# A transformer tower on one core: first part and attention in one block, the last group's products inside the attention's first steps

### What does this kernel compute?

```python
# x: (32, 4, 128, 256) fp32: 32 batches of 128 tokens in 4 views
base, others = x[:, 0], x[:, 1:]
dots = einsum('bsf,bntf->bnst', base, others)
sim = dots / norm(base) / norm(others)
aligned = einsum('bnst,bntf->bnsf', sim, others)
h = concat([base, aligned]) @ W.T + b                 # (32, 128, 256)
n = layernorm(h)
Q, K, V = n @ Wq + bq, n @ Wk + bk, n @ Wv + bv       # 16 heads of 16, one K and V for all
h = h + softmax(Q K^T / 4) V @ Wo + bo                # within each batch of 128 tokens
n = layernorm(h)
gate = softmax(n @ Wg + bg); e = argmax(gate)         # 8 experts, one for each token
h = h + gate[e] * (silu(n @ W1[e] + b1[e]) @ W2[e] + b2[e])
```

### What was edited?

The first and second blocks become one block with no barrier between them. The first part's loop ends at `t = B`; what is left of it (transposes of the last batch, the tiles of group 7, their terms and stores) stands in the first steps of the attention's loops, with waits of its own on tiles and banks that both use. Three further pieces move: the transpose of `b1` goes from the end of the first part to ahead of its first product, POOL takes the low terms behind the layer norm instead of ahead of it, and the tiles that outlive the first part (`terms`, `xnT_hi`, ...) are kept apart from those that the attention's tiles lie on.

```diff
@@ sync
-                for b in range(2, B + GROUP + 7):
+                for b in range(2, B + 3):
...
-                for n in range(2 * TILES):
-                    sp.wait_ge(terms_stored[n], 16 * TERMS * GROUPS2 // 2)
+                sp.wait_ge(mix_ready, B)
+                for n in range(CHUNKS):
+                    load_part(sp, 1, n)
+                for t in range(B + LAG2 + 1):
+                    if (at := tile_at(t + B + 3 - 6)) and at[1] < TILES:
+                        store_terms(*at)
...
@@ gpsimd
+                    layer_norm(b)
+                    gp.tensor_tensor(hb_all[:, b, :], h[b % 2][:, :], wo_bias[:, :], ALU.add).then_inc(hb_done, 1)
                     if (at := tile_at(b)) and at[1] < TILES:
                         terms_low(*at)
-                    layer_norm(b)
-                    gp.tensor_tensor(hb_all[:, b, :], h[b % 2][:, :], wo_bias[:, :], ALU.add).then_inc(hb_done, 1)
...
+                gp.wait_ge(mix_ready, B)
+                gp.wait_ge(hb_done, B)
+                gp.wait_ge(low_done, TILES * (GROUPS2 - 1))
                 for n in range(NQ):
                     gp.memset(kT[n][SROWS:SROWS + MPARTS, :], 1.0).then_inc(part2_const, 1)
...
@@ tensor
                 pe.wait_ge(gp_setup, 9)
-                for t in range(B + GROUP + 1):
+                pe.wait_ge(b1_loaded, 16)
+                nc.tensor.transpose(base_ps[:, 0:NE * HC], b1_in[:, :], ident[0:NE * HC, 0:NE * HC]).then_inc(b1_ready, 1)
+                for t in range(B + 1):
...
                 pe.wait_ge(part2_const, NQ)
...
                 for t in range(B + LAG2 + 1):
+                    if t == 0:
+                        xn_transposes(B - 1)
+                        pe.wait_ge(v_done, GROUPS2 - 1)
+                    if at := tile_at(t + B + 1):
+                        if at[1] < TILES:
+                            qkv_tile(*at)
+                        else:
+                            v_transposes(at[0])
                     if 0 <= t - 3 < B:
                         scores_T(0, t - 3)
...
@@ vector
                 for t in range(B + LAG2 + 1):
+                    if t == 0:
+                        xnT_low(B - 1)
+                    if (at := tile_at(t + B)) and at[1] == TILES:
+                        v_copy(at[0])
+                    if (at := tile_at(t + B + 1)) and at[1] < TILES:
+                        terms_rest(*at)
...
```

More of the change, by code:

```diff
@@ L155, in load_part @@
             if n == 0:
+                for m in range(TILES):
+                    sp.wait_ge(terms_stored[g % 2 * TILES + m], 16 * TERMS * (g // 2 + 1))
                 sp.dma_start(kT[k][0:SROWS, :], k_terms[g]).then_inc(group_loaded[k], 16)
@@ L158, in load_part @@
             sp.dma_start(qT[k][0:SROWS, heads, :], q_terms[g, :, heads, :]).then_inc(group_loaded[k], 16)
+        norms2 = [sbf(f"norms2{k}", [P, NV]) for k in range(2)]
+        inv_norm = [sbf(f"inv_norm{k}", [P, NV]) for k in range(4)]
+        bn = sbf("bn", [P, 6])
+        mean_var = [sbf(f"mean_var{k}", [P, 2]) for k in range(2)]
+        ln_scale = sbf("ln_scale", [P, 2])
+        xn = [sbf(f"xn{k}", [P, E]) for k in range(2)]
+        xnT_hi = [sbf(f"xnT_hi{k}", [P, KC, GW], fp32r) for k in range(2)]
+        xnT_lo = [sbf(f"xnT_lo{k}", [P, KC, GW], fp32r) for k in range(2)]
+        qkv_w_hi, qkv_w_lo = sbf("qkv_w_hi", [P, KC, TILES * P], fp32r), sbf("qkv_w_lo", [P, KC, TILES * P], fp32r)
+        rest = [sbf(f"rest{k}", [P, GW]) for k in range(2)]
+        terms = [sbf(f"terms{k}", [P, 3, GW], bf16) for k in range(2 * TILES)]
+        vT = sbf("vT", [DK, GW])
         part1 = ExitStack()
@@ L162, in sb1 @@
             return part1.enter_context(nc.sbuf_tensor(name, shape, dt))
+        moving_hi = [sb1(f"moving_hi{k}", [P, KC, 9, P], fp32r) for k in range(2)]
+        moving_lo = [sb1(f"moving_lo{k}", [P, KC, 9, P], fp32r) for k in range(2)]
+        xT_hi = [sb1(f"xT_hi{k}", [P, NO, KC, P], fp32r) for k in range(2)]
+        xT_lo = [sb1(f"xT_lo{k}", [P, NO, KC, P], fp32r) for k in range(2)]
+        dots_hi = [sb1(f"dots_hi{k}", [P, NO, 3 * P], fp32r) for k in range(2)]
+        dots_lo = [sb1(f"dots_lo{k}", [P, NO, 3 * P], fp32r) for k in range(2)]
         xin = [sb1(f"xin{k}", [P, NV, F]) for k in range(2)]
         xT_in = [sb1(f"xT_in{k}", [P, NV, KC, P]) for k in range(2)]
[L165 to L170, removed]
         base = [sb1(f"base{k}", [P, E]) for k in range(2)]
         h = [sb1(f"h{k}", [P, E]) for k in range(2)]
[L173 to L182, removed]
         qkv_w = hb_all[:, B - NV * KC - TILES:B - NV * KC, :].rearrange("p a e -> p (a e)").rearrange("p (c n) -> p c n", c=KC)
@@ L208, in tower, with sb2 @@
         base_ps, mix_ps = bank[2], bank[3]
+        part1.close()
+        part2 = ExitStack()
+        def sb2(name, shape, dt=fp32):
+            return [part2.enter_context(nc.sbuf_tensor(f"{name}{k}", shape, dt)) for k in range(2)]
+        qT += [part2.enter_context(nc.sbuf_tensor(f"qT{k}", [SROWS + MPARTS, HEADS, GW], bf16)) for k in range(1, NQ)]
+        kT += [part2.enter_context(nc.sbuf_tensor(f"kT{k}", [SROWS + MPARTS, GW], bf16)) for k in range(1, NQ)]
+        neg_max = sb2("neg_max", [P, HEADS])
+        max_parts = sb2("max_parts", [P, MPARTS, HEADS], bf16)
+        max_T = sb2("max_T", [MPARTS * HEADS, P], bf16)
+        probs = sb2("probs", [P, HEADS, P])
+        pvT = sb2("pvT", [P, HB, P])
+        inv_sum = sb2("inv_sum", [P, HEADS])
+        context = sb2("context", [P, HEADS, DK])
+        contextT = sb2("contextT", [P, KC, P])
+        row = sb2("row", [P, 2, E])
+        bn2 = sb2("bn2_", [P, 6])
+        mv2 = sb2("mv2_", [P, 2])
+        ln2 = sb2("ln2_", [P, 2])
+        xn2T = sb2("xn2T", [P, KC, P])
+        s_ready, max_done, sT_ready, exp_done = ([sem(f"{name}{half}") for half in range(2)]
+                                                 for name in ("s_ready", "max_done", "sT_ready", "exp_done"))
+        max1_done, max_parts_ready = sem("max1_done"), sem("max_parts_ready")
+        maxT_ready, maxT_copied = sem("maxT_ready"), sem("maxT_copied")
+        max_rows = [sem(f"max_rows{k}") for k in range(2)]
+        pv_ready, pvT_copied, pv_back, inv_sum_ready, context_ready = (
+            sem("pv_ready"), sem("pvT_copied"), sem("pv_back"), sem("inv_sum_ready"), sem("context_ready"))
+        ctxT_ready, ctxT_copied, attn_ready, h2_ready = sem("ctxT_ready"), sem("ctxT_copied"), sem("attn_ready"), sem("h2_ready")
+        bn2_done, stats2_ready, ln2_chain, xn2_ready = sem("bn2_done"), sem("stats2_ready"), sem("ln2_chain"), sem("xn2_ready")
+        row_stored = [sem(f"row_stored{k}") for k in range(2)]
+        xn2T_ready, xn2T_copied, gate_ready, gate_stored = sem("xn2T_ready"), sem("xn2T_copied"), sem("gate_ready"), sem("gate_stored")
+        part2_const = sem("part2_const")
+        HH = HEADS // 2
+        pv_ps, back_ps, attn_ps, small_ps = bank[0], bank[1], bank[2], bank[3]
+        turn_ps = pv_ps
+        turn_bf = pv_ps[:, :].bitcast(bf16)
+        LAG2 = 9
         with nc.Block() as block:
@@ L247, in _ @@
                     if b == B:
[L248 to L249 removed]
                         for n in range(CHUNKS):
                             load_part(sp, 0, n)
[L252 to L253 removed]
+                sp.wait_ge(mix_ready, B)
[4 more added lines that the diff above has]
+                        store_terms(*at)
+                    g, n = divmod(t + 5, GROUP)
+                    if 2 <= g < GROUPS2:
+                        if g >= NQ:
+                            sp.wait_ge(sT_ready[1], GROUP * (g - NQ + 1))
+                        load_part(sp, g, n)
+                    if 0 <= t - 7 < B:
+                        b, k = t - 7, (t - 7) % 2
+                        sp.wait_ge(h2_ready, b + 1)
+                        sp.dma_start(residual_rows[b * P:(b + 1) * P, :], row[k][:, 1, :]).then_inc(row_stored[k], 16)
+                        sp.wait_ge(xn2_ready, b + 1)
+                        sp.dma_start(normed_rows[b * P:(b + 1) * P, :], row[k][:, 0, :]).then_inc(row_stored[k], 16)
             @block.gpsimd
@@ new lines, in _, with split_max @@
+                gp.wait_ge(hb_done, B)
+                gp.wait_ge(low_done, TILES * (GROUPS2 - 1))
+                for n in range(NQ):
+                    gp.memset(kT[n][SROWS:SROWS + MPARTS, :], 1.0).then_inc(part2_const, 1)
+                def split_max(b):
+                    k = b % 2
+                    for half in range(2):
+                        gp.wait_ge(max_done[half], b + 1)
+                    wait(gp, maxT_ready, b - 1)
+                    gp.tensor_copy(max_parts[k][:, 0, :], neg_max[k][:, :]).then_inc(max1_done, 1)
+                    gp.wait_ge(max1_done, b + 1)
+                    gp.tensor_tensor(max_parts[k][:, 1, :], neg_max[k][:, :], max_parts[k][:, 0, :],
+                                     ALU.subtract).then_inc(max_parts_ready, 1)
@@ new lines, in send_max, with layer_norm2 @@
+                def send_max(b):
```

(182 more changed lines are left out.)

248 lines of the change are left out of this document (15 added, 233 removed).

### What did one profiled run look like?

How to read it: one execution, slowest core, us unless ns; L and a number is a source line. 1 busy time by engine, 2 the same in 40 slices (tenths; PEclk the granted TensorE clock), 3 DMA queues, 4 the chain that set the end, 5 groups by cost and what they waited for, 6 DMA issues and landing times. The chain is left out here.

```text
span 800.5 us, 15730 instructions
## 1 busy us (share of the span) xinstructions
PE 685.9 (86%) x5071; PEld 600.5 (75%) x5071; DVE 564.9 (71%) x1080; ACT 510.8 (64%) x1030; POOL 481.1 (60%) x748
## 2 busy tenths in 40 slices
PE   3899999999972699999999435999899989979985
PEld 2888998889862346666665334999898989979985
DVE  4678888888842367777774584888777868758863
ACT  6687877787621256666666214787676867758762
POOL 4468777877742135445554356577676667776774
PEclk9899999999985599999999656999999999989998
DMA  7555777677836325444311165676666767757610
GB/s 261 192 174 176 230 237 217 214 216 238 222 82 157 96 67 140 134 124 131 110 56 55 46 217 173 204 233 226 214 195 213 220 191 240 233 172 231 200 51 2
DMA packets 80562, 135.89 MB, mean 170 GB/s; under 512 B 10817, under 2 KB 59424, under 8 KB 80480
## 3 DMA queue, kind: packets, MB, share of 16 engines
q1 hardware_dynamic: 72416, 121.04, 48.9%
q0 software_dynamic: 7920, 13.44, 5.3%
q10 hardware_dynamic: 144, 0.39, 0.2%
HBM read 112.24 MB, written 27.79 MB: 175 GB/s over the span
## 5 line engine op out<-in xcount | busy, mean ns | idle before, releaser
L863 DVE TENSOR_REDUCE neg_max<-wide 128x8 f32<-128x1024 f32 x64 | 78.0, 1224 | 59.6 <-PE wide L713 55.5
L135 DVE TENSOR_TENSOR w_lo<-w_in,w_hi 128x512 fp32r<-128x512 f32 x138 | 118.7, 862 | 0.0
L1168 ACT ACTIVATE hidden<-wide,b_cols 128x256 f32<-128x256 f32 x184 | 76.9, 469 | 50.2 <-PE wide L141 48.1
L139 PE MATMUL bank<-w_hi,hidden_hi 128*128 128x256 f32 x368 | 106.9, 291 | 0.0
L139 PE MATMUL wide<-slotT_hi,w_hi 128*128 128x256 f32 x368 | 104.4, 284 | 1.4 <-DVE slotT_lo L135 1.4
L140 PE MATMUL bank<-w_lo,hidden_hi 128*128 128x256 f32 x368 | 105.0, 285 | 0.0
L141 PE MATMUL bank<-w_hi,hidden_lo 128*128 128x256 f32 x368 | 105.0, 285 | 0.0
L140 PE MATMUL wide<-slotT_lo,w_hi 128*128 128x256 f32 x368 | 104.2, 283 | 0.0
L141 PE MATMUL wide<-slotT_hi,w_lo 128*128 128x256 f32 x368 | 104.1, 283 | 0.0
L816 ACT ACTIVATE probs<-wide 128x1024 f32<-128x1024 f32 x64 | 65.4, 1023 | 37.1 <-PE wide L724 37.0
L456 ACT ACTIVATE dots_hi<-wide,inv_norm 128x384 fp32r<-128x384 f32 x96 | 55.8, 582 | 46.9 <-PE wide L141 41.7
(11 more groups left out here) (200 smaller groups left out, 1993.2 us busy)
## 6 DMA issues: line engine op xcount, KB each, us to landing
w_in<-in_L_ffn_W SPq DMA_DIRECT2D x46, 1024.0 KB, 5.2
xT_in<-in_xT SPq DMA_DIRECT2D x32, 512.0 KB, 4.0
xin<-in_x SPq DMA_DIRECT2D x32, 512.0 KB, 3.7
q_terms<-terms SPq DMA_DIRECT2D x96, 128.0 KB, 3.0
qT<-q_terms SPq DMA_DIRECT2D x32, 384.0 KB, 4.0
residual_rows<-row SPq DMA_DIRECT2D x32, 128.0 KB, 2.3
normed_rows<-row SPq DMA_DIRECT2D x32, 128.0 KB, 1.7
b_rows<-in_L_ffn_b SPq DMA_DIRECT2D x23, 128.0 KB, 5.0
```

The source lines that it names most:

```text
L135: return nc.vector.tensor_tensor(dst, src, hi_part.bitcast(fp32), ALU.subtract)
L139: nc.tensor.matmul(acc, a_hi, b_hi, start=first, stop=False)
L863: nc.vector.tensor_reduce(out=neg_max[b % 2][:, half * HH:(half + 1) * HH], in_=wide[:, 2 * half:2 * half + 2, :].rearrange("p a (h s) -> ...
L1168: last = nc.scalar.activation(hidden[:, c, :], wide[:, p, (c % 2) * SLOT_TOKENS:(c % 2 + 1) * SLOT_TOKENS], ACT.Silu, bias=b1_cols[k][:, c ...
```

### How long did it take before?

| what | value |
|---|---|
| median of 3 runs | 805.67 us (803.89 to 805.88) |
| profiled execution, its own time | 802.23 us |
| profiled execution, span | 800.5 us |
| busy share PE, PEld, DVE, ACT, POOL | 86%, 75%, 71%, 64%, 60% |

### Faster or slower?

Faster: a run takes 1.0% less time than it did.

The changed kernel takes 793.88 us (median of 4 runs, 791.42 to 799.15) against 804.78 us before (4 runs): a ratio of 0.9897, with a 95% interval of 0.9855 to 0.9940. It is faster by about 1%. Its profiled execution took 794.99 us, with a span of 793.2 us.

A forecast was written before the change was run, and what follows sets the result against it. At the border between first part and attention, the prediction took nothing to be bound by an engine's work: PE waits. Border 15, low terms 4, less 3 for `b1`, gave 16 us gained: 789.5 us, range 782 to 798.

The forecast's parts named there:

- The border: Between first part and attention: scores 16 us earlier, some 5 us of tiles added, 4 us given back; about 15 us gained.
- the first scores 16 us earlier: At the border: scores need only the first tile, at most 4.7 us, so start at about 237.5 or 239 us.
- 5 us for two tiles inside the attention's steps: Attention's first steps: two tiles add some 5 us, most of it on the way to the first transposed scores.
- 4 for a shorter wait on the maxima's transfer: Ahead of the transposed scores: the transfer waits 4 us less, since the next group's loads start earlier.
- the forecast's way to a slower time: Interleaved tiles keep the clock at half level some 40 us longer, costing about 20 us: 810 us; chance of slower 0.07.
- The low terms behind the layer norm: First part: moving them shortens the chain to the normalised rows, for which PE loses 7.9 us; 4 us gained.
- The wait for `b1` at the start: Start of first part: PE waits for `b1` until about 16.9 us, much of it hidden by later waits; 3 us lost.

### Why was the prediction right, and where a step of it failed?

**The main cause.** The kernel is faster because TensorE no longer waits, between the first part and the attention, until the last stores of query and key terms have landed. From the last row `h` of the first part to the first exponential of the attention it took 41.92 us before (41.43 in a second profile) and takes 25.93 after (25.95 in a second): 16.0 us less. To single the wait out, the one block was kept and the last group's three tiles put in a row ahead of the attention: this stretch took 27.69 us and the kernel 795.56. With the same order, and TensorE made to wait for the landed stores ahead of its first scores, it took 37.18 and 806.02. So the wait for the stores is worth 9.5 of the 16.0 us and 10.5 us of the time. The kernel with the wait takes about as long as the one before (ratio 1.0029, interval 0.9998 to 1.0059), although its border is still 4.7 us shorter: 2.9 us of that are lost in the first part by the move of the low terms, told below.

Those 4.7 us are the transfer of the maxima that the transposed scores need: it was waited for 6.95 us behind the barrier and 1.57 with the wait alone, where on the other hand the first scores start 0.6 us later behind `h`. The barrier itself cost little beyond the landing that it waited for. From the end of the last store's issue to the first scores it took 3.76 us before, of which 1.5 are POOL's fill of ones behind the barrier, and 1.95 with the wait alone.

**The border, forecast at 15 us.** Right in size, though not in all of its parts. The forecast had the first scores 16 us earlier: one tile of at most 4.7 us instead of three tiles, their stores and the barrier, less 1 to 2 us for POOL's fill of ones, which now stands ahead of the last transposes. Relative to the last `h` the scores came 15.6 us earlier (26.68 to 11.05 us). But two errors cancelled there. The first product came 8.3 us behind `h` instead of 4.8, so 3.5 us later, of which 1.0 goes back to POOL's last low term, which the change moved ahead of the fill (7.35 us with this move undone); and the tile took 2.7 us.

The forecast then added 5 us for two tiles inside the attention's steps and gave back 4 for a shorter wait on the maxima's transfer. The stretch from first to transposed scores went from 14.17 to 13.81 us, with that wait 3.7 us shorter (6.95 to 3.25), so the two terms nearly cancel, as forecast. Another 2.1 us came later, between the first exponential and the last logits (181.81 to 179.66 us). That the half clock would last longer was the forecast's way to a slower time; instead the granted clock was 0.74 to 0.78 from 240 to 270 us and 1.00 from 270, where it had been 0.59 and then 0.50 until 280. That these 2.1 us are the clock's was not tried by itself.

**The tiles' place inside the steps** mattered little. With the three tiles run in a row ahead of the attention, still without the wait for stores, the first exponential came 1.7 us later, and 0.6 us of it was left at the last logits; the medians are 3.2 us apart (795.56 and 792.41).

**The low terms behind the layer norm, forecast at 4 us gained: this step failed, in its sign.** Three bf16 terms are made of each query and key tile, and POOL makes the lowest. The prediction read 7.9 us of PE waiting for normalised rows in the first part and took it that this work of POOL ahead of the layer norm (1.16 us a tile) was in that chain. In the changed kernel the wait from 30 to 229 us grew, and with the move undone it was 7.6 again:

```profile
PE bank L468 <- POOL xn L361: 11.7, 16, 1.0
```

The waits of POOL from 60 to 220 us tell why nothing was gained, first of the kernel before:

```profile
POOL terms L306 <- DVE terms L563: 22.2, 18, 2.4
...
POOL ln_scale L291 <- DVE mean_var L530: 4.7, 6, 0.8
```

and of the kernel after:

```profile
POOL ln_scale L352 <- DVE mean_var L807: 23.0, 17, 1.7
```

POOL was ahead of VectorE in both: without the low terms in front, it waits 23.0 us for VectorE's statistics, where it waited 22.2 for the terms and 4.7 for the statistics. And the low terms now fall on VectorE's split of the next batch into high and low parts, as one step of the timeline after shows:

```profile
156.30 1.16 POOL L367 TENSOR_TENSOR terms<-rest,terms 128x512 bf16<-128x512 f32 x1
...
156.46 1.29 DVE L133 TENSOR_TENSOR moving_lo<-xT_in,moving_hi 128x256 fp32r<-128x256 f32 x1 [1.05 <-ACT xT_hi L647]
```

The subtraction takes 1.29 us there, and 0.42 to 0.50 where it does not start under a low term. It stands ahead of the next `h` in VectorE's program, so `h`, its statistics and the normalised row all come later. From the second to the last `h` the first part takes 198.22 us instead of 195.46. With this one move undone it took 195.53 us, the subtraction's mean fell from 854 to 459 ns (453 before the change), and the kernel took 788.11 us, 4.3 us below the changed one. So this part of the change costs 2.7 us in the first part and about 1.3 more at the border.

In that step the subtraction starts 0.16 us behind POOL's low term and ends 0.3 us behind it (157.75 against 157.46). Why the two don't run side by side at their usual times, no run tried.

**The wait for `b1` at the start, forecast at 3 us lost.** The changed kernel transposes `b1` ahead of its first product, so PE must wait until `b1` has landed. The forecast was too much. In the timeline of the kernel before, and then of the kernel after:

```profile
24.36 0.48 DVE L525 SCALAR_TENSOR_TENSOR h<-bank,inv_norm,base 128x256 f32<-128x256 f32 x1
...
32.57 0.48 DVE L525 SCALAR_TENSOR_TENSOR h<-bank,inv_norm,base 128x256 f32<-128x256 f32 x1
```
```profile
16.69 0.34 PE L500 MATMUL bank<-ident,b_in 64*128 64x64 f32 x1 [16.69 <-DMA b_in<-in_L_ffn_b]
16.96 0.69 PE L137 MATMUL wide<-moving_hi,xT_hi 128*128 128x384 f32 x1
...
27.13 0.48 DVE L802 SCALAR_TENSOR_TENSOR h<-bank,inv_norm,base 128x256 f32<-128x256 f32 x1
...
32.92 0.48 DVE L802 SCALAR_TENSOR_TENSOR h<-bank,inv_norm,base 128x256 f32<-128x256 f32 x1
```

The first product starts 7.6 us later and the first `h` 2.8 us later, but the second `h` only 0.35 us later. Two things took up the rest: a later wait of PE for `dots_lo` shrank from 5.00 to 0.62 us, and from 24 to 26 us the granted clock was 1.00 where it had been 0.50. Over all profiles the second `h` lies at 32.1 to 32.6 us with the transpose at the end and at 31.8 to 33.1 with it at the start, so no loss of much over 1 us is left.

**The sum.** Forecast: 15 + 4 - 3 = 16 us gained. Shown by the traces up to the last logits: 16.0 + 2.1 - 2.8 - 0.35 = 15.0 us (451.76 to 436.73). So far the total is nearly right, by luck: it hid two wrong terms, a gain of 4 that was a loss of 2.8 and a loss of 3 that was nearly none, while the border with what follows it gave 3 us more than forecast. At the end about 11 us were measured (804.78 to 793.88), 5 below the forecast, and most of that lies behind the last logits.

**What stays open: 4 us in the expert block,** whose code the change does not touch. Its length differs from one execution to the next: 348.7 and 354.0 us in two profiles of the kernel before, 356.5 and 353.4 in two of the kernel after, and 354.7 to 356.1 in the three variants of it. Nearly all of the experts' steps (from one step's first finished rows to the next's) take 11.4 to 15 us, and one to three of them in an execution over 18, at places that differ. One such step in the kernel after, PE alone in the timeline, and then the stretch before it and its own:

```profile
683.70 0.41 PE L1162 MATMUL bank<-ident,normed 128*128 128x128 f32 x2 [1.32 <-DMA normed<-normed_rows,gather_ids]
688.01 0.69 PE L1162 MATMUL bank<-ident,normed 128*128 128x128 f32 x2 [3.91 <-DMA normed<-normed_rows,gather_ids]
```
```profile
670.00:680.00 10.00, 9.70 (x82) 9.65 (x83) 7.58 (x12) 6.92 (x13) 7.67 (x7) 1.00 0.60 197
680.00:690.00 10.00, 4.77 (x33) 4.37 (x32) 3.07 (x7) 4.10 (x6) 6.83 (x9) 0.74 0.70 250
```

A gathered row block lands late, PE stands still for 3.91 us, and the granted clock is 0.74 in its stretch, where it was 1.00 in the one before. Two profiles of each kernel lie 3.5 us apart in the mean and 3 to 5 us apart among themselves, so they don't tell whether the change makes such steps more frequent. The medians of all runs point that way (about 11 us gained where the last logits come 14 to 15 us earlier); no run isolated it, and the cause stays open.

### What carries over to other kernels?

The barrier between these two stages cost what it made the next stage wait for, and that was mostly the landing of stores which nothing near the border reads (9.5 of the 16.0 us gained there). With waits of the readers' own the barrier could go, and the place of the work around it mattered little. Before an instruction of an engine is moved out of a chain, look at what that engine waits for right behind it (here POOL waited for VectorE either way, 26.9 us before and 23.0 after) and at what the other engine does at the place to which the instruction goes. Terms of a sum that are each a few microseconds should be read off at marks inside the kernel, since a total that looks right can be errors that cancel.

### What did the runs show of the hardware?

A 128x256 subtraction on VectorE took 1.29 us when it started 0.16 us behind a 128x512 subtraction of POOL, which took its usual 1.16 us (at 156.30 us of the changed kernel), and 0.42 to 0.50 us where it did not start under one. It was so in all 11 such steps from 60 to 220 us: 1.28 to 1.36 us on VectorE, 1.16 to 1.18 on POOL. In six other steps POOL's was the later one, by 0.65 us, behind a 128x768 subtraction on VectorE that took 1.5 us, and took 1.88 to 1.89 us; its mean from 60 to 220 us went from 1.17 us before to 1.42 after. At the border of the changed kernel a 128x512 cast on VectorE took 1.35 us when it started 0.09 us behind the same POOL subtraction (at 247.88 us), and 0.43 without it (at 244.50 us).

At the start of the changed kernel, where TensorE began 7.6 us later than before but then had no pause above 0.62 us, its first mixing products took 0.28 us each at 24.5 us, at a granted clock of 1.00. In a second profile of the kernel before, with an earlier start and a pause of 4.71 us, they took 0.41 us each at 22 us, at a granted clock of 0.50. Whether the pause makes this difference, no run tried. In the changed kernel the 128x384 products took 0.52 us each at 21 us and 0.34 at 26 us, at a granted clock of 1.00 both times.
